# Attention and FFN block on one core: the weight setup rewritten, eight lone projection steps, weight loads in pieces

**Trace summary.** One profiled execution on the slowest core, in us unless ns is written; L12 is line 12 of the kernel. 1 busy time (PEld: TensorE's weight loads), 2 busy tenths in 40 slices (PEclk: granted clock), 3 DMA queues, 4 the chain that ended last, 5 costly groups with the idle time before them and its releaser, 6 DMA issues.

```text
span 746.3 us, 12065 instructions
## 1 busy us (share of the span) xinstructions
PE 671.1 (90%) x3900; PEld 331.1 (44%) x3900; DVE 360.3 (48%) x749; ACT 302.7 (41%) x478; POOL 321.6 (43%) x436
## 2 busy tenths in 40 slices
PE   5686688888899999869799999999999999999995
PEld 4554344444444444333344444444444444444442
DVE  3634596777657787737354564322223221332222
ACT  1334346656655565635443444033311432133311
POOL 3079775766664444514334444123312333223321
PEclk9778899999999999979899999999999999999998
DMA  7122634333233222650003200010001000000001
GB/s 155 51 71 71 170 101 115 87 88 99 87 87 87 73 72 72 226 130 30 14 29 86 70 15 0 15 42 0 0 1 42 14 0 0 28 28 0 0 0 56
DMA packets 55529, 43.16 MB, mean 58 GB/s; under 512 B 31105, under 2 KB 45505, under 8 KB 55489
## 3 DMA queue, kind: packets, MB, share of 16 engines
q1 hardware_dynamic: 52352, 36.35, 17.5%
q0 software_dynamic: 3136, 6.29, 2.8%
HBM read 26.77 MB, written 12.71 MB: 53 GB/s over the span
## 4 chain that ended last, share of the span: by engine, by line
PE 78%; ACT 5%; issue 5%; DVE 4%; DMA 4%; POOL 2%; SPq 1%; ACTq 0%; POOLq 0%; DVEq 0%
PE PS L1304 30%; PE PS L1328 15%; PE PS L1272 10%; PE PS L1284 7%; PE PS L1176 4%; PE PS L1229 3%; DMA STK<-NMD 2%; ACT REG_P L719 1%; PE PS L1246 1%; PE PS L1197 1%; PE PS L1255 1%; DVE rowmax L941 1%; PE PS L1295 1%; PE PS L1231 1%; DVE REG_W L914 1%
## 5 line engine op out<-in xcount | busy, mean ns | idle before, releaser
L1304 PE MATMUL PS<-OT,REG_W 128*128 (+1 forms) x1024 | 223.6, 379 | 0.0
L719 ACT ACTIVATE REG_P<-PS,kscale 128x512 f32<-128x512 f32 x160 | 106.4, 689 | 119.8 <-PE PS L1250 72.2
L1304 PEld LDWEIGHTS PS<-OT,REG_W 128*128 (+1 forms) x1024 | 99.8, 98 | 121.6 <-issue 3.8
L941 DVE TENSOR_REDUCE rowmax<-PS 128x1 f32<-128x512 f32 (+3 forms) x176 | 109.0, 629 | 69.1 <-PE PS L1231 68.9
L608 POOL TENSOR_TENSOR REG_P<-STK,REG_P 128x512 f32 (+1 forms) x64 | 74.1, 1157 | 110.9 <-ACT REG_P L750 109.9
L1045 DVE SCALAR_TENSOR_TENSOR STK<-PS,sup,STK 128x512 f32<-128x512 f32 x64 | 48.0, 750 | 140.3 <-PE PS L1304 134.7
L565 POOL TENSOR_SCALAR_AFFINE_SELECT REG_P<-REG_P 128x256 f32<-128x256 f32 (+1 forms) x160 | 57.3, 361 | 117.7 <-ACT REG_P L719 117.7
L750 ACT ACTIVATE REG_P<-STK 128x512 f32 (+1 forms) x64 | 40.1, 627 | 92.7 <-DVE STK L1045 92.7
L1229 PE MATMUL PS<-STK 96*128 96x512 f16 (+3 forms) x256 | 65.5, 308 | 6.6 <-DVE rowmax L941 3.4
L1284 PE MATMUL PS<-WoT,OT 128*128 128x512 f32 x128 | 58.1, 596 | 0.0
L1328 PE MATMUL PS<-STK,REG_P 128*128 128x512 f16 x256 | 57.9, 379 | 0.0
(11 more groups left out here) (152 smaller groups left out, 845.3 us busy)
## 6 DMA issues: line engine op xcount, KB each, us to landing
REG_W<-in_L_attn_x SPq DMA_DIRECT2D x32, 256.0 KB, 3.1
STK<-SX SPq DMA_DIRECT2D x48, 128.0 KB, 3.0
STK<-SK SPq DMA_DIRECT2D x48, 128.0 KB, 3.4
SX<-REG_W SPq DMA_DIRECT2D x16, 256.0 KB, 3.4
SK<-REG_W SPq DMA_DIRECT2D x16, 256.0 KB, 2.0
out_x<-WoT SPq DMA_DIRECT2D x16, 256.0 KB, 2.0
REG_W<-in_L_ffn_w_gate POOLq DMA_DIRECT2D x1, 2048.0 KB, 8.1
REG_W<-in_L_ffn_w_up POOLq DMA_DIRECT2D x1, 2048.0 KB, 14.0
```

The source lines that it names most:

```text
L719: act.activation(prob[:, n % 2, k, :], bank(2 + v % 2), ACT.Exp, scale=kscale[:, 2:3])\
L941: dve.tensor_reduce(rowmax[:, n % 2, heads[0]:heads[-1] + 1, s], PS[:, u % 2, 0:len(heads) * w].rearrange("p (i c) -> p i c", c=w), AX.X, ...
L1304: last = pe.matmul(bank(2 * m + u).rearrange("p (s t) -> p s t", t=P), w_gu[:, m, k, bass.ds(i * P, P)], x2T[:, bass.ds(c * GROUPS + k, 1) ...
```

**Starting point.**

| | before |
|---|---|
| time, median of 3 runs | 745.98 us (745.61 to 746.51) |
| profiled execution: time | 748.2 us |
| its span | 746.3 us |
| mean granted clock of PE | 0.965 |
| busy PE / DVE / ACT / POOL | 671.1 / 360.3 / 302.7 / 321.6 us |
| share of the chain that ended last: PE / ACT / issue / DVE / DMA / POOL | 78 / 5 / 5 / 4 / 4 / 2% |

**Task.**

```python
# B, S, E, H, L = 4, 512, 512, 16, 128; HD = E // H = 32
def attention(x, ...):
    xh = x.reshape(B, S, H, HD).transpose(0, 2, 1, 3)
    c = einsum('bhsd,hld->bhsl', xh, Wdkv)
    c = (c - c.mean(-1)) * rsqrt(c.var(-1) + 1e-05) * ln_g + ln_b
    absorbed = einsum('hij,hlj->hil', Wq, Wuk)
    q_lat = einsum('bhsd,hdl->bhsl', xh, absorbed)
    scores = einsum('bhsl,bhtl->bhst', q_lat, c) / sqrt(L)
    w = softmax(where(tril, scores, -inf))
    oh = einsum('bhst,bhtd->bhsd', w, einsum('bhsl,hld->bhsd', c, Wuv))
    oh = einsum('bhsd,hed->bhse', oh, Wo_h)
    return oh.transpose(0, 2, 1, 3).reshape(B, S, E) @ Wo.T + bo
def ffn(x, ...):                       # int8 weights, 512 -> 2048 -> 512
    gate = silu((x @ w_gate) * s_gate)
    return ((gate * ((x @ w_up) * s_up)) @ w_down) * s_down
x = x + layernorm(attention(layernorm(x)))
x = x + layernorm(ffn(layernorm(x)))
```

**Patch.** Setup: the first x tile is loaded first, the block-diagonal weights, layer-norm vectors and scales are issued from ScalarE's queue, the rest from SP. Ahead of the steps stand only G, A, U, N and the first tile's layer norm and transpose; the key bound, M, key bias, value bias, Wo transposes and output bias move into projection steps as `leftovers`. The value bound with its scale is dropped. `LEAD` goes from 9 to 8, the keys' lag from 7 to 6 steps, the stack load's from 8 to 7. The low half of x moves from GpSimd to VectorE for the first seven tiles. Mixing starts one step later, its output projection in four slots instead of one. The gate and up weights come in eight transfers instead of two.

```diff
-LEAD = 9
-MIX_AT = [99 + 11 * t for t in range(8)] + [185, 192, 199, 203, 207, 211, 215, 219]
+LEAD = 8
+EARLY_LOW = 7
+WARM = 8
+MIX_AT = [110 + 11 * t for t in range(7)] + [184, 187, 191, 195, 199, 205, 209, 213, 217]
+GATE_UP_AT = [163 + 3 * n for n in range(2 * GROUPS)]
-PAIRED = 9
+PAIRED = 8
 # sync
-            sp.dma_start(by_head(wdkv_sb), ...)      # then wuk, wuv, ln_g, ln_b, s_gate, s_up, bdq and bdo in turns, Wo, bo, s_down
-            for t in range(4):
-                load_p_x(t)
+            load_p_x(0)
+            sp.dma_start(by_head(wdkv_sb), ...)      # then wuv, wuk, x tiles 1 to 3, Wo, bo, s_down
-                                  (1, LEAD + 1, negmax_in), (5, 8, load_stack), (9, 7, store_k)])
+                                  (1, LEAD + 1, negmax_in), (1, 7, store_k), (2, 7, load_stack)])
 # gpsimd
-                for m, w in enumerate((w_gate, w_up)):
-                    pool.dma_start(w_gu[:, m, :, :], w.rearrange("(k p) n -> p k n", p=P)).then_inc(wgu_in, 16)
+                pool.dma_start(w_gu[:, m, k, :], (w_gate, w_up)[m][P * k:P * k + P, :]).then_inc(wgu_in, 16)
-                projection(slot, [(1, 3, value), (3, 0, x_scale), (4, 2, x_low), (7, 2, inverse), (8, 2, scaled_x)])
+                projection(slot, [(3, 0, since(EARLY, x_scale)), (4, 2, since(EARLY_LOW, x_low)), (7, 2, inverse),
+                                  (8, 2, scaled_x), (9, 5, value)])
-                if slot == 14 * ASLOTS:
-                    load_gate_up()
+                if slot in GATE_UP_AT:
+                    load_gate_up(GATE_UP_AT.index(slot))
 # scalar, ahead of the steps
+            for n, v in enumerate((ln_g, ln_b)):
+                act.dma_start(vec_rows[16 * n:16 * n + 16, :], v).then_inc(vecs_in, 16)
+            act.wait_ge(setup_dve, nth(SETUP_DVE, "bdzero"))
+            for dst, w, arrived in ((bdo, Wo_h, bdo_in), (bdq, Wq, bdq_in)):
+                for a in range(GH):
+                    act.dma_start(dst[HD * a:HD * a + HD, :, HD * a:HD * a + HD], ...).then_inc(arrived, 16)
+            for n, v in ((2, s_gate), (3, s_up)):
+                act.dma_start(vec_rows[16 * n:16 * n + 16, :], ...).then_inc(vecs_in, 16)
+            ln(0)
...
-                projection(slot, [(1, 1, ln), (2, 2, x_high), (4, 2, value_raw), (6, 7, key_high), (8, 3, scaled_xT),
-                                  (10, 1, xT), (10, 3, bo_total)])
+                projection(slot, [(1, 1, since(1, ln)), (4, 2, value_raw), (6, 1, since(1, xT)), (7, 1, since(1, x_high)),
+                                  (8, 3, scaled_xT), (10, 6, key_high), (10, 2, leftovers)])
 # vector
+            def x_low(t):
+                dve.wait_ge(p_xhi_ready, t + 1)
+                dve.tensor_tensor(p_xs[:, t % 2, :, 1, :], bank(6).rearrange("p (g c) -> p g c", c=P),
+                                  p_xs[:, t % 2, :, 0, :], ALU.subtract).then_inc(p_xlo_ready, 1)
-                                  (7, 7, key_low), (8, 3, fuse_limits)])
+                projection(slot, [(8, 1, lambda t: x_low(t) if t < EARLY_LOW else None), (9, 2, leftovers), (10, 6, key_low)])
 # tensor, in the steps
-                if t == 0:                                                  # leftovers before: bo, fuseT
+                if t == 1:                                                  # leftovers after
+                    pe.matmul(bank(2), ones[:, :], absA, start=True, stop=True).then_inc(setup_pe, 1)
+                    products(3, tile_of(wc), tile_of(gA))                   # M
+                if t == 2:                                                  # key bias, value bias
+                    products(0, tile_of(bU), lambda g: ones[:, :])
+                if t in (3, 4):                                             # two Wo transposes each
+                        transposes(2 + k % 2, lambda g: wo_nat[:, g, P * k:P * k + P])
+                if t == 5:                                                  # bo, fuseT; at t == 6 fuseall
+                        last = pe.matmul(bank(1), vb_sb[:, g, :], WoT[:, g, :], start=False, stop=(g == GROUPS - 1))
 # tensor, ahead of the steps
+            for _ in range(WARM):
+                pe.matmul(PS[:, 3, 0:P], ones[:, :], ones[:, :], start=True, stop=True)
+            pe.matmul(bank(0), ones[:, :], wdkv_sb, start=True, stop=True).then_inc(setup_pe, 1)
+            transposes(2, tile_of(wuv_sb))
+            transposes(1, tile_of(wuk_sb))
+            transposes(7, group_of(bdo))
+            xln_T(0)
+            transposes(3, group_of(bdq))
+            products(0, group_of(wuvT), group_of(bdoT))                     # U
+            products(4, tile_of(wc), tile_of(wc))                           # G
+            products(7, tile_of(wc), tile_of(gU))                           # N
+            products(1, group_of(wukT), group_of(bdqT))                     # A
-                projection(slot, [(1, 2, gram_values), (2, 3, leftovers), (5, 7, keys), (7, 3, scaled_T), (9, 1, xln_T)])
+                projection(slot, [(1, 2, gram_values), (2, 2, leftovers), (5, 1, since(1, xln_T)), (7, 3, scaled_T), (9, 6, keys)])
-                mixing(slot, [(0, project), (14, x2_transposes)])
+                mixing(slot, [(g, lambda t, g=g: project(t, g)) for g in range(GROUPS)] + [(14, x2_transposes)])
```

More of the change, by code:

```diff
@@ L45 @@
 EARLY = 2
[L48 to L52, removed]
+SETUP_PE = ["mean", "wuvT", "wukT", "bdoT", "bdqT", "vecT", "U", "G", "N", "A",
+            "keybound", "M", "keybias", "vb", "woT0", "woT1", "woT2", "woT3", "bo", "fuseT", "fuseall"]
+SETUP_DVE = ["ones", "bdzero", "Wc", "wukT", "bdqT", "vecT", "gU", "N", "absA", "gA", "bA", "bU", "fusemax",
+             "bounds", "M", "keybias", "vb", "fusered", "fusebound"]
+SETUP_ACT = ["wuvT", "bdoT", "G", "N", "woT0", "woT1", "woT2", "woT3", "bo"]
 def nth(order, name):
     return order.index(name) + 1
[L60 to L89, removed]
 def wait(eng, sem, value):
@@ L104, in wait_apart @@
     eng.sem_inc(tally, 1)
[L107 to L124, removed]
 def unrolled(n, stages):
@@ L156, in projection, with since @@
             fn(step - lag)
+def since(first, stage):
+    return lambda t: stage(t) if t >= first else None
 def mixing(slot, stages):
@@ L258, in block_kernel @@
         vec_rows = carve(REG_P, 7680, [P])
-        gA, bA, absA, gU, bU, absU = (carve(OT, EMB * n, [EMB]) for n in range(6))
+        gA, bA, absA, gU, bU = (carve(OT, EMB * n, [EMB]) for n in range(5))
         p_prod = carve(REG_W, 0, [EMB])
@@ L428, in _ @@
         def _(sp):
[L429 to L443, removed]
             def load_p_x(t):
@@ L469, in load_stack @@
                 for stack, parts in ((0, (0, 1, 0)), (1, (0, 0, 1))):
+                    if stack == 1:
+                        stored(sp, k_stored, n)
                     for i, part in enumerate(parts):
@@ L485, in negmax_in @@
                              NMD[n % 2].rearrange("(j p r) i -> p r j i", j=4, p=2)).then_inc(nm_in[n % 3], 16)
-            for t in range(4):
+            load_p_x(0)
+            sp.dma_start(by_head(wdkv_sb), Wdkv.rearrange("h l d -> l h d")).then_inc(wdkv_in, 16)
+            sp.dma_start(by_head(wuv_sb), Wuv.rearrange("h l d -> l h d")).then_inc(heads_in, 16)
+            sp.dma_start(by_head(wuk_sb), Wuk.rearrange("h l d -> l h d")).then_inc(heads_in, 16)
+            for t in range(1, 4):
                 load_p_x(t)
+            sp.dma_start(wo_nat, Wo.rearrange("(m p) n -> p m n", p=P)).then_inc(wo_in, 16)
+            sp.dma_start(bo_all[:, :], bo.partition_broadcast(P)).then_inc(rows_in, 16)
+            sp.dma_start(sdown[:, :], s_down.partition_broadcast(P)).then_inc(rows_in, 16)
             def load_o_x(t):
@@ L519, in _ @@
                                pattern=[[-1, P]], channel_multiplier=1).then_inc(consts_ready, 1)
[L520 to L524, removed]
+            pool.memset(GMN[:, :, :, :], 0.0).then_inc(consts_ready, 1)
+            pool.wait_ge(consts_ready, 10)
             def x_scale(t):
@@ L540, in inverse @@
                 pool.wait_ge(p_var_eps, t + 1)
+                wait(pool, p_value_ready, t - 3)
                 pool.tensor_tensor(p_nw[:, t % 4, 1, :], p_nw[:, t % 4, 0, :], halfneg[:, :].to_broadcast([P, HEADS]),
@@ L571, in scaled, with load_gate_up @@
                 pool.tensor_tensor(OT[:, n, :], OT[:, n, :], RA[:, :], ALU.mult).then_inc(o_scaled, 1)
[L573 to L577, removed]
-                for m, w in enumerate((w_gate, w_up)):
-                    pool.dma_start(w_gu[:, m, :, :], w.rearrange("(k p) n -> p k n", p=P)).then_inc(wgu_in, 16)
+            def load_gate_up(n):
+                m, k = divmod(n, GROUPS)
+                if n == 0:
+                    for parity in range(2):
+                        pool.wait_ge(k_stored[parity], 16 * QUADS // 2)
+                        pool.wait_ge(x_stored[parity], 16 * TILES // 2)
```

(153 more changed lines are left out.)

120 lines of the change are left out of this document (46 added, 74 removed).

**After the run.** Run time stayed within half a per cent, down by 0.3%.

| | before | after |
|---|---|---|
| time, median of 14 runs each | 745.7 us (742.97 to 747.99) | 743.4 us (741.03 to 745.39) |
| profiled execution: time / span | 748.2 / 746.3 us | 743.02 / 741.3 us |
| mean granted clock of PE | 0.965 | 0.979 |
| first scores start | 84.86 us | 61.67 us |
| row maxima of quad 9 / 13 / 15 ready | 241.03 / 307.70 / 348.53 us | 223.75 / 304.50 / 340.69 us |

Ratio after to before 0.997, 95% interval 0.9956 to 0.9985: 0.3% faster, an interval that leaves out zero, where 717 us had been forecast. The middle rows tell where it went. The change is 23.2 us ahead at the first scores, 17.3 us at quad 9, 3.2 us at quad 13, then 7.8 us at quad 15 and 4.0 us at the first gate matmul. What the setup gained, attention took back, above all between quads 9 and 13, where output projection and keys run in the same steps.

The account below looks back on a forecast made before the run. Up to the first scores a chain, not TensorE, was taken as the bound. Setup -16, lone steps -8, weight loads -6, moved steps +2 and mixing -1 summed to -29, so 717 us, range 706 to 729 us.

Parts of the forecast that it names:

- Setup: Before the first Gram step: asking for only U, G, N and A and loading from two queues saves some 16 us.
- Lone steps: Projection steps before attention, paced by GpSimd: floor 5.5 us instead of 6.63 us, eight steps instead of nine; 8 us saved.
- Weight loads: Gate and up weights in eight pieces give back 6 of the 10.6 us lost at a row-maximum load.
- Mixing in four slots: In the mixing steps, matmuls spread over four slots take 1 us less.
- Work moved into attention and the tail: One projection step now under busy attention and one mixing step in the tail: 2 us more.
- the strongest way to a slower end: New order puts a wait into 16 attention steps: 2.2 us each, 35 us, about 752 us; chance of slower 0.02.

**Why the prediction was wrong.**

**The main cause.** The kernel became 2.3 us shorter (745.7 to 743.4 us) instead of 29, because of the slot in which the change empties the keys out of PSUM. ScalarE takes the high half of each key tile and VectorE the low half; the change put both into slot 10 of the step's 11, behind an exp whose input TensorE makes only after the long weighted sums. Keys, output projection, Gram products and transposes share one PSUM bank, so TensorE stood still until VectorE had taken the low half: 10.1 us in all ahead of Gram products in eight steps, 7.4 us ahead of the output projection in four others. In the steps with output projection its granted clock also fell for a while to the lower of its two levels, most times just after such a wait: between the row maxima of quads 9 and 13 the mean was 0.94 of full speed, and 1.00 without the wait, and for as many matmuls TensorE was busy 67.9 us instead of 62.2 us. With both halves taken one slot earlier and TensorE's own order untouched, the kernel took 719.6 us: that order alone cost 23.8 us. With the output projection in one slot again as well, it took 714.5 us.

Point by point, what was forecast and what the runs showed:

- **Setup, 16 us saved from cutting it to what the first Gram step needs: right.** First Gram matmuls moved from 36.26 to 18.42 us, 17.8 us.
- **Lone steps, 8 us saved from eight shorter steps: too large, but near.** From the first Gram matmuls to the first scores it was 48.6 us and became 43.3 us, 5.3 us saved. GpSimd's period did fall from 6.63 to 5.6 us, but only in the middle: in two early periods of 7.87 and 7.00 us the chain ran through some 6 us of moved setup work on VectorE. The forecast had set part of its gain aside for such work, but looked for it on TensorE, because eight Gram matmuls had taken 3.80 us; in the changed kernel most groups of eight took 1.99 us. Setup and lone steps together were forecast at 24 us and gave 23.2 us.
- **Weight loads, 6 us saved from eight pieces: right in mechanism, a little small.** Alone on the kernel before they saved 8.2 us; undone in the changed kernel they cost 8.5 us.
- **Mixing in four slots, 1 us saved: wrong in sign.** In one slot again the kernel was 4.1 us shorter with the wait and 5.1 us shorter without it.
- **Work moved into attention and the tail, 2 us lost: somewhat small.** From the last row maxima to the first gate matmul it was 29.6 us before and 33.4 us after. In four profiles with the projection in one slot it was 31.4 to 33.1 us, so the extra mixing tile and the rest of the tail cost 2 to 3.5 us and the split about 2 us more.
- **The step that failed: leaving attention's own steps as they were.** The sum took them over at their old length. That a new order of transposes, keys and values might put a wait into the 16 attention steps was named as the strongest way to a slower end, at 2.2 us a step and 35 us in all, but kept out of the sum and given a chance of 2%. It happened at two thirds of that size: 24 us over 15 intervals between quads, 1.6 us each on average (1.2 us in most projection steps, 2.0 to 3.7 us in the mixing steps).
- **What is luck in it.** With that wait gone the time is 719.6 us, against a forecast of 717. But attention's steps were not the old ones even then: five of them were 6.9 us longer in all than before, the three at a batch's first keys most of it, and the others 6.9 us shorter (15.56 instead of 16.63 us in most projection steps), beside what the weight loads gave. That the two cancel was no part of the forecast.
- **A second wait of the same kind.** The first keys of each batch stood one slot behind ScalarE's copy of the batch's last scaled tile, three waits of up to 1.7 us. The copy taken earlier, beside attention only, brought 714.5 to 711.7 us, with intervals that just touch; taken earlier in the lone steps too, those became 4.7 us longer and nothing was won.

What stays open: why moving the transposes and copies to slots 6 to 8 lengthened attention's projection steps from 15.6 to 16.6 us; what the value bias in the lone steps is worth at the end (1.3 us by medians, with overlapping intervals); and why the clock fell after some of the waits of 1.85 us and not after one of them.

**What to carry to other kernels.**

When a diff shortens a software pipeline by a step, list for each shared PSUM bank who writes it, who empties it and in which slot; the lag that was cut was somebody's slack. An emptying operation should stand in its engine's order ahead of any work that waits for a long block of matmuls, since it is the order, not the engine's load, that delays it: here ScalarE was 41% busy and still held TensorE up. A gain at the start is worth only what every later stage hands on, so follow it stage by stage (first scores, quad 9, quad 13, first gate matmul) rather than as one sum.

**What the runs showed of the hardware.**

Waits of 1.2 to 1.9 us on TensorE can cost more than their length: taking away 17.5 us of them, and one of 1.7 us more, was worth 23.8 us. Of the mixing steps with one wait of 1.85 us, that in which the granted clock stayed at 1.00 took 18.50 us, and those in which it fell for a while (means of 0.91 and 0.92) took 19.9 to 20.2 us, for the same matmuls; a pair of projection matmuls took 2.02 us at a granted clock of 0.50 and 1.08 us at 1.00. And a small transfer can be held up by a large one from another queue by several times its own length: 8 KB took 14.16 us beside two 2 MB loads and 3.54 us without.
